# Scan and attention kernel on 8 cores: comparisons of the gate search on GpSimd, and the first score matmul on 128 rows

**Profiler page.** The page is one execution under the profiler, slowest core; times in us unless marked ns, Lnnn a source line. Parts: engine busy times, 40 slices in busy tenths (PEclk is TensorE's granted clock), DMA queues, the critical chain, the costliest instruction groups (busy, mean ns, idle before and its releaser), DMA issues.

```text
span 776.9 us, 17558 instructions; the slowest of 8 cores (774.3 to 776.9 us)
## 1 busy us (share of the span) xinstructions
PE 615.3 (79%) x3947; PEld 475.3 (61%) x3947; DVE 679.0 (87%) x5471; ACT 508.8 (65%) x2167; POOL 296.7 (38%) x588
## 2 busy tenths in 40 slices
PE   4455555788966588886658888589999999999995
PEld 2333433566644356664435666468888888888884
DVE  1999999999999999999999999789778788778765
ACT  2787777677776767777676777446566575565642
POOL 2344352356644235664423567332312303215001
PEclk9999999999999999999999999999999999999997
DMA  4122126000000000000000000000000000000000
GB/s 99 44 68 63 48 68 191 2 2 2 0 2 2 2 2 0 2 2 2 2 0 2 2 2 2 0 1 1 1 1 1 1 2 1 1 1 1 2 1 14
DMA packets 5814, 12.48 MB, mean 16 GB/s; under 512 B 976, under 2 KB 2640, under 8 KB 5584
## 3 DMA queue, kind: packets, MB, share of 16 engines
q1 hardware_dynamic: 5712, 11.37, 5.1%
HBM read 11.10 MB, written 0.26 MB: 15 GB/s over the span
## 4 chain that ended last, share of the span: by engine, by line
PE 48%; DVE 42%; ACT 5%; issue 3%; POOL 1%; DMA 1%; POOLq 0%; DVEq 0%; ACTq 0%
PE bank L1257 8%; PE bank L1543 7%; DVE terms L974 7%; PE bank L1367 6%; PE bank L1570 6%; DVE rz_row L948 5%; DVE k_scores L966 5%; DVE terms L956 4%; DVE coeffs L979 4%; DVE terms L934 4%; PE bank L1348 4%; DVE terms L961 3%; PE bank L1585 3%; PE bank L1584 3%; DVE bank L956 3%
## 5 line engine op out<-in xcount | busy, mean ns | idle before, releaser
L1348 PE MATMUL bank<-base_scores,raw 32*32 32x31 f32 (+15 forms) x896 | 131.7, 231 | 133.2 <-DVE raw L961 117.1
L1348 PEld LDWEIGHTS bank<-base_scores,raw 32*32 32x32 f32 x896 | 79.2, 135 | 207.1 <-DVE raw L961 179.1
L685 ACT ACTIVATE bank<-k_scores,shift 32x32 f32<-32x32 f32 x448 | 139.0, 310 | 77.0 <-DVE k_scores L966 62.3
L692 ACT ACTIVATE k_scores<-bank,rz_row 32x31 f32<-32x31 f32 (+1 forms) x448 | 117.0, 261 | 18.7 <-PE bank L1348 16.9
L974 DVE CUSTOM_DVE_ANT_0 terms<-k_scores,bank,rz_row 32x32 f32<-32x32 f32 x446 | 111.5, 250 | 5.4 <-ACT k_scores L692 5.4
L961 DVE CUSTOM_DVE_ANT_0 terms<-coeffs,bank 32x32 f32<-32x32 f32 x448 | 95.0, 212 | 0.0
L966 DVE SCALAR_TENSOR_TENSOR k_scores<-bank,rz_row,shift 32x1 f32<-32x1 f32 x447 | 92.0, 206 | 0.0
L823 ACT COPY pT<-bank 128x512 f32<-128x512 f32 x64 | 37.5, 586 | 80.1 <-PE bank L1257 78.7
L979 DVE TENSOR_SCALAR coeffs<-raw,rz_row 32x1 f32<-32x1 f32 x448 | 88.3, 197 | 0.1
L934 DVE CUSTOM_DVE_ANT_0 terms<-k_scores,bank 32x32 f32<-32x32 f32 x447 | 84.6, 189 | 0.0
L956 DVE CUSTOM_DVE_ANT_0 terms<-k_scores,bank 32x32 f32<-32x32 f32 x447 | 80.1, 179 | 0.0
(11 more groups left out here) (249 smaller groups left out, 1749.1 us busy)
## 6 DMA issues: line engine op xcount, KB each, us to landing
wraw<-in_wsplit SPq DMA_DIRECT2D x21, 256.0 KB, 2.7
wo<-in_wo SPq DMA_DIRECT2D x1, 4096.0 KB, 16.3
rows<-in_rows SPq DMA_DIRECT2D x1, 320.0 KB, 5.0
xs<-in_x SPq DMA_DIRECT2D x1, 256.0 KB, 2.8
w<-in_w SPq DMA_DIRECT2D x1, 256.0 KB, 5.3
out<-res SPq DMA_DIRECT2D x2, 128.0 KB, 1.9
attn_rows<-in_attn_rows SPq DMA_DIRECT2D x1, 128.0 KB, 4.2
wsel<-in_wsel SPq DMA_DIRECT2D x1, 128.0 KB, 4.2
```

What stands on the lines that cost most here:

```text
L685: nc.scalar.activation(by_slot(e_row[n % 2]), row(m, u), ACT.Exp, bias=shift[:, n % 2:n % 2 + 1], scale=-1.0, accum_out=z_row[n % 2]).then ...
L692: nc.scalar.activation(key_block(m)[:, u, after(u):], column_bank[:, 0:ROWS - after(u)], ACT.Identity, scale=rz_row[:, n % 4:n % 4 + 1]).t ...
L1348: nc.tensor.matmul(column_bank[:, 0:ROWS - after(u)], raw[:, n % 4:n % 4 + 1].to_broadcast([KEYS, KEYS]), base_scores[:, m % 2, after(u):R ...
```

**Timings so far.**

| what | value |
|---|---|
| time, median of 3 runs | 778.89 us (778.21 to 779.56) |
| profiled execution | 778.68 us |
| its span on the slowest core | 776.9 us (cores 774.3 to 776.9) |
| VectorE busy | 679.0 us (87%) |
| TensorE busy | 615.3 us (79%) |
| ScalarE busy | 508.8 us (65%) |
| GpSimd busy | 296.7 us (38%) |
| granted TensorE clock | full from 27 to 745 us |

**Reference program.**

```python
def step(buf, q_i):                                   # 448 steps, each needs the one before
    ki = concat([buf, 0])
    alpha = softmax((q_i * ki) @ w2_w + w2_b)
    v_i = sum(ki * alpha)
    return concat([buf[1:], v_i]), v_i

def _gate(x, Wsel):                                   # 16 heads, 8 experts, for values and for outputs
    s = sigmoid(einsum('bsd,hed->bhse', x, Wsel))
    _, idx = top_k(s, 2)
    return s * one_hot(idx, E).sum(-2)

def _moe_attn(x, ...):
    q, k = rope(x Wq), rope(x Wk)                     # 64 features per head
    v = einsum('bsd,bhse,hedp->bhsp', x, gv, Wv)
    att = softmax(q k^T / sqrt(64))                   # 512 x 512 per head
    o = att @ v
    return einsum('bhsp,bhse,hepd->bsd', o, go, Wo)
```

**Modification.** In the scan, the clamp and the four comparisons per group of 128 tokens move to GpSimd; VectorE keeps the four maxima. On GpSimd a comparison is two instructions, a subtraction and a test for zero. The places of the maxima in the scan are new, and so are the places where GpSimd takes its parts. In the attention, `kh` gets a separate half for each head, is set to zero once by GpSimd, and the first score matmul then runs on all 128 rows, 64 of which meet zeros. ScalarE still copies 64 rows per head. `res` now shares its memory with `probs`, and `kh` is allocated earlier.

```diff
+LARGEST_AT = ((2, 11), (2, 15), (3, 5), (3, 9))
-SEARCH_AT = ((2, 6), (2, 11), (2, 12), (2, 15), (3, 1), (3, 6), (3, 7), (3, 10), (3, 11))
...
+        kh = sb("kh", [P, 2, S], F32R)
...
-        kh = sb("kh", [P, S], F32R)
...
-        res = sb("res", [P, ST, D])
+        res = probs[:, 0, :].rearrange("p (t d) -> p t d", t=ST)
...
             def found(t, i):
-                pool.wait_ge(s["search"], t * SEARCH + i)
+                pool.wait_ge(s["largest_found"], 4 * t + i)
...
+            def equal(out_, x, y):
+                op(out_, x, y, ALU.subtract)
+                return nc.gpsimd.tensor_scalar(out_, out_, 0.0, None, ALU.is_equal)
+
+            def where_largest(x):
+                own.done(equal(candidates_g, x, largest_all))
                 searched(nc.gpsimd.tensor_tensor(candidates_g, candidates_g, rank_all, ALU.mult))
+            def hold_gates(t):
+                pool.wait_ge(s["known_gate"], 3 * t + 1)
+                nc.gpsimd.tensor_scalar(gates, gates, FAR, None, ALU.min).then_inc(s["gates_held"], 1)
+
+            def first_candidates(t):
+                found(t, 1)
+                where_largest(gates_g)
+
             def without_first(t):
-                found(t, 5)
+                found(t, 2)
+                own.done(equal(chosen_g, largest_all, rank_all))
                 op(others, chosen, column(const_four[:], G * E), ALU.mult)
                 searched(nc.gpsimd.tensor_tensor(others, gates, others, ALU.subtract))
+            def second_candidates(t):
+                found(t, 3)
+                where_largest(others_g)
+
             def known_gates(t):
-                found(t, SEARCH)
+                found(t, 4)
+                own.done(equal(others_g, largest_all, rank_all))
                 op(chosen, chosen, others, ALU.add)
...
+                    elif j == 2:
+                        hold_gates(t)
                     elif j == 3:
-                        ranked(t, 7)
+                        second_candidates(t)
...
                     elif j == 2:
-                        ranked(t, 3)
+                        first_candidates(t)
...
             mean_products(FIRST)
+            nc.gpsimd.memset(kh[:].bitcast(F32), 0.0).then_inc(s["kh_cleared"], 1)
...
                 if (j, u) == GATE_LOG:
-                    act.wait_ge(s["search"], t * SEARCH + 1)
+                    act.wait_ge(s["gates_held"], t + 1)
...
-                nc.scalar.copy(kh[qa, :], sk[ka, head, :].bitcast(F32)).then_inc(s["kh_ready"], 1)
+                if m < 2:
+                    act.wait_ge(s["kh_cleared"], 1)
+                nc.scalar.copy(kh[qa, head, :], sk[ka, head, :].bitcast(F32)).then_inc(s["kh_ready"], 1)
...
-            def search(t, i):
-                ...
+            def known_largest(t, i):
+                if i:
+                    dve.wait_ge(s["searched"], 3 * t + i)
                 else:
+                    dve.wait_ge(s["known_gate"], 3 * t + 3)
+                nc.vector.tensor_reduce(largest[:], (gates_g, candidates_g, others_g, candidates_g)[i], AX, ALU.max)\
+                    .then_inc(s["largest_found"], 1)
...
-                        a = halves[head]
                         q = slice(st * P, (st + 1) * P)
-                        nc.tensor.matmul(bank[t % 2][:], sq[a, head, q], kh[a, :], start=True, stop=False)
+                        nc.tensor.matmul(bank[t % 2][:], sq[:, head, q], kh[:, head, :], start=True, stop=False)
```

More of the change, by code:

```diff
@@ L80 @@
 V_TRANSPOSE, V_EXP, V_LOG, V_SIGMOID, X1_STATS, X1_MOMENTS = (0, 2), (0, 4), (0, 8), (0, 9), (0, 12), (0, 13)
+LARGEST_AT = ((2, 11), (2, 15), (3, 5), (3, 9))
 X2_STATS, X2_MOMENTS, X2_TRANSPOSE, XT_COPY = (1, 4), (1, 5), (1, 11), (1, 14)
 LOGITS, GATE_EXP, GATE_LOG, GATE_SIGMOID = (2, 2), (2, 4), (2, 8), (2, 9)
-SEARCH_AT = ((2, 6), (2, 11), (2, 12), (2, 15), (3, 1), (3, 6), (3, 7), (3, 10), (3, 11))
-SEARCH = len(SEARCH_AT)
-PRODUCTS = (3, 5, 7)
 UNITS_FROM = 3
@@ L250, in build @@
         hT = v_all[:].rearrange("p h t d -> p (h t d)")[:, 0:FCH * S].rearrange("p (c s) -> p c s", c=FCH)
-        res = sb("res", [P, ST, D])
+        res = probs[:, 0, :].rearrange("p (t d) -> p t d", t=ST)
         names = """loaded loaded_late loaded_last x_loaded consts
             known_v_mm known_v_exp known_gated known_var known_x1 known_x2 known_x2_mm known_xt known_xt_split
-            known_logits known_gate search search_pool gv_known known_unit_mm known_unit known_values
+            known_logits known_gate gates_held largest_found searched known_unit_mm known_unit known_values
             var rstd dve_own pool_own
@@ L261, in build @@
             x2_ready x2_transposed xtn_ready logits e_gate e_held xhi_ready xlo_ready
-            v_mm qk_mm qk_read vm_ready v_ready qk_ready qk_transposed qk_high kh_ready qk_low
+            v_mm qk_mm qk_read vm_ready v_ready qk_ready qk_transposed qk_high kh_cleared kh_ready qk_low
             s_mm s_max s_exp p_transposed pT_ready o_mm u_ready u_transposed uT_sb uT_low wo_split sum_inverted y_mm yT_ready z_transposed
@@ L479, in _ @@
             rank_all = rank[:].unsqueeze(1).to_broadcast([P, G, E])
-            candidates_g = candidates.rearrange("p (g e) -> p g e", e=E)
+            gates_g, candidates_g, chosen_g, others_g = (x.rearrange("p (g e) -> p g e", e=E)
+                                                         for x in (gates, candidates, chosen, others))
+            largest_all = largest[:].unsqueeze(2).to_broadcast([P, G, E])
             def found(t, i):
-                pool.wait_ge(s["search"], t * SEARCH + i)
+                pool.wait_ge(s["largest_found"], 4 * t + i)
             def searched(ins):
-                ins.then_inc(s["search_pool"], 1)
-            def ranked(t, i):
-                found(t, i)
-                searched(nc.gpsimd.tensor_tensor(candidates_g, candidates_g, rank_all, ALU.mult))
+                ins.then_inc(s["searched"], 1)
+            def equal(out_, x, y):
[3 more added lines that the diff above has]
+                own.done(equal(candidates_g, x, largest_all))
+                searched(nc.gpsimd.tensor_tensor(candidates_g, candidates_g, rank_all, ALU.mult))
+            def hold_gates(t):
[4 more added lines that the diff above has]
+                where_largest(gates_g)
             def without_first(t):
-                found(t, 5)
+                found(t, 2)
+                own.done(equal(chosen_g, largest_all, rank_all))
                 op(others, chosen, column(const_four[:], G * E), ALU.mult)
                 searched(nc.gpsimd.tensor_tensor(others, gates, others, ALU.subtract))
+            def second_candidates(t):
+                found(t, 3)
+                where_largest(others_g)
             def known_gates(t):
-                found(t, SEARCH)
+                found(t, 4)
+                own.done(equal(others_g, largest_all, rank_all))
                 op(chosen, chosen, others, ALU.add)
@@ L994, in _ @@
             rank_g = rank[:].unsqueeze(1).to_broadcast([P, G, E])
-            def search(t, i):
[L999 to L1002, removed]
-                else:
[L1004 to L1017, removed]
+            def known_largest(t, i):
+                if i:
+                    dve.wait_ge(s["searched"], 3 * t + i)
+                else:
+                    dve.wait_ge(s["known_gate"], 3 * t + 3)
+                nc.vector.tensor_reduce(largest[:], (gates_g, candidates_g, others_g, candidates_g)[i], AX, ALU.max)\
+                    .then_inc(s["largest_found"], 1)
             def known_moments_of(written):
@@ L1045, in _ @@
                         known_moments_of(counted)
[L1046 to L1049, removed]
+                    if (j, u) in LARGEST_AT:
+                        known_largest(t, LARGEST_AT.index((j, u)))
             dve.wait_ge(s["loaded_late"], 16 * len(LATE))
@@ L1644, in _ @@
             pe.wait_ge(s["w_split"], NW)
+            pe.wait_ge(s["kh_cleared"], 1)
             queries_keys(0, 0, 0)
```

**Estimate beforehand.** The prediction took TensorE to limit the attention and VectorE the scan. From 778.9 us it took 20 us for the attention (25 less 5 given back) and 6 us for the scan: 752.9 us, stated as 753, range 747 to 762.

**Effect.** The kernel now needs 3.5% less time.

The changed kernel takes 751.85 us (751.06 to 752.19), the kernel before in the same comparison 779.22 us: a ratio of 0.9648, 95% interval [0.9632, 0.9665], 27.4 us less. The forecast was 753 us.

The account below looks back on a forecast made before the run.

Parts of the forecast that it names:

- Step 1: Attention, score matmuls: the pair's 0.39 us excess comes from changing between 128 and 64 rows; removal takes 25 us off TensorE.
- Step 2: Attention: slots with rotations or low parts become bound by VectorE, giving back 5 us, so the gain is 20 us.
- Step 3: Scan: VectorE loses 5.7 us of clamps and comparisons plus 1.3 us, less 1 us for late answers; gain 6 us.
- late answers of GpSimd: Scan: GpSimd's results reach VectorE's dependent maxima late despite four or more steps between; 1 us taken off the gain.
- GpSimd's work: Scan: each comparison becomes two GpSimd instructions of at most 0.72 us, some 6 us per group, fitting its idle time.
- Step 4: Scan, VectorE: one slow comparison of 1.7 us instead of 0.41 us goes too, 1.3 us more gained.
- The total: Whole kernel: 778.9 us less 20 us in the attention and 6 us in the scan gives 752.9 us.
- The rival outcome: Attention gains nothing, rows not causing 0.43 us; scan: GpSimd late, some 3 us per group; 782 us; chance of slower 0.03.

**Why the prediction came out right, and where its terms were off.**

**What made the kernel faster.** The main cause is in the attention: TensorE no longer changes between 128 and 64 rows twice in each of 64 slots. The attention's part alone took 756.3 us against 778.9 us, 22.6 of the 27.4 us; with the whole change but the first score matmul left on 64 rows the kernel took 773.6 us, so the rows alone are worth 21.7 us. Each of the two score matmuls held the chain of waits for 0.43 us, and holds it for 0.23 us now, while TensorE was and is the limit of the stage (on core 3 busy 233.9 of 235 us before, 209.6 of 212 us after).

**Step 1, the price of a score matmul.** The prediction compared two matmuls of the same width, one group on 128 rows throughout (three in 0.70 us) and the pair that mixed 64 and 128 rows (0.86 us for two), and took the excess, 0.39 us, as the price of the change of rows. That was right, and so was putting it on the change and not on the 64 rows: with the 64-row matmul issued twice in a row the second took 0.23 us, the first 0.43 us, and the kernel took 15.1 us more (64 x 0.23 = 14.7 us), not 27. In that run the starts show the price in both directions: from 128 to 64 rows and back, the first matmul behind a change starts about 0.1 us late, and the one after it another 0.1 us. The weight loads show the mechanism. In the kernel before, the weights of the second score matmul (L1585) are loaded 0.43 us behind those of the first (L1584), just when the second matmul itself starts:

```profile
627.06 0.18 PEld L1584 LDWEIGHTS bank<-kh,sq 64*128 64x128 f32 x1
627.49 0.19 PEld L1585 LDWEIGHTS bank<-sk,sq 128*128 128x128 f32 x1 [0.24 <-issue]
627.62 0.57 PEld L1257 LDWEIGHTS bank<-ident,probs 128*128 128x128 f32 x4
```

In the kernel after, the second load (L1591) starts 0.11 us behind the first (L1590), under the running matmul:

```profile
586.71 0.19 PEld L1590 LDWEIGHTS bank<-kh,sq 128*128 128x128 f32 x1
586.82 0.19 PEld L1591 LDWEIGHTS bank<-sk,sq 128*128 128x128 f32 x1
```

The load behind the change started 0.43 us after the load in front of it, the load behind an equal matmul 0.11 us after. The Trainium skill, "TensorEngine Tiling (Array Packing)", section "Key Properties", says that changing the tiling mode drains the engine. The traces agree: the profile gives the form 64*128 to the first score matmul of before and 128*128 to its neighbours, and puts 0.20 us on each change.

**Step 2, what VectorE gives back.** The prediction took 5 us off the 25 us (64 slots x 0.39 us) because slots with rotations or low parts would become bound by VectorE. This term was too large. On core 3 the stage shrank by 23.0 us, so 2.0 us were given back. TensorE's idle time rose from 1.1 us to 2.5 us. The row of the kernel before behind the first of these:

```profile
510.50:745.50 235.00, 233.93 (x1638) 197.75 (x1639) 186.59 (x370) 139.28 (x292) 60.63 (x80) 1.00 0.00 1
```

From the ninth unit to the last the stage went from 204.3 to 184.8 us, on every core within 0.1 us; that is 0.35 us a unit. More than half of the units lost 0.38 us or more, but of each eight one lost only 0.17 us and two 0.3 us. In the one that lost least, the load of weights for the output matmuls (L1550) waits some 0.2 us that it didn't wait before. The profile names no engine for this wait, so it doesn't show whether VectorE is behind it:

```profile
PEld bank L1550 <- issue: 2.2, 9, 0.5
```

The first eight units took 28.3 to 30.0 us in the kernel before, by core, and 26.6 us on all cores of the kernel after; core 3 was the one with 30.0 us. That is why the stage lost 23.0 us there and 21.3 to 22.4 us on the others. VectorE's queue absorbs the heavy slots: its wait for the scores before the row maxima fell from 25.1 to 6.1 us, first the kernel before and then the one after:

```profile
DVE smax L1135 <- PE bank L1585: 25.1, 41, 0.9
```

```profile
DVE smax L1142 <- PE bank L1591: 6.1, 12, 0.5
```

What was read as a coming limit was slack of 25 us that took the shorter slots. Of this slack 6.1 us in 12 waits are left; at what point VectorE would limit the stage, no run shows.

**Step 3, the scan.** Predicted 6 us, measured 5.4 us with the scan's part alone (773.6 us), and 5.2 us between the first and the last column of coefficients with the whole change. The sum was put together from 5.7 us of durations, 1.3 us for one slow comparison, less 1 us for late answers of GpSimd. Its total fits, but two of its terms don't, and their errors partly cancel. A duration is more than an instruction costs on a busy VectorE: the next instruction starts before the end of a wide one. In the kernel before:

```profile
132.74 0.41 DVE L1014 TENSOR_TENSOR ln_tmp<-ln_tmp,largest 128x256 f32<-128x256 f32 x1
133.07 0.15 DVE L948 RECIPROCAL rz_row<-bank 32x1 f32<-32x1 f32 x1
...
126.33 0.28 DVE L1002 TENSOR_SCALAR ln_tmp<-ln_tmp 128x256 f32<-128x256 f32 x1
126.53 0.15 DVE L948 RECIPROCAL rz_row<-bank 32x1 f32<-32x1 f32 x1
```

From start to start a comparison cost 0.34 us and not 0.41, the clamp 0.20 us and not 0.28: 4 x 0.34 + 0.20 = 1.6 us per group of 128 tokens where the prediction had 1.9 us. The steps of the scan got back a little less still. By the starts of the columns of coefficients, the second and the third group became 1.4 us shorter each. The first became 2.3 us shorter: 1.4 us, and the 1.3 us of the slow comparison, less 0.4 us for one late answer (the step with the third maximum took 1.68 us in the first group and 1.26 us in the others). That adds up to the 5.2 us. So the comparisons and clamps were worth 4.3 us and not 5.7, and the late answers cost 0.4 us and not 1.

GpSimd's work was put too low: the prediction took at most 0.72 us for each of the two instructions of a comparison, but the test for zero took 0.85 us. That makes 4 x (0.63 + 0.85) + 0.86 = 6.8 us per group of tokens and not 6 us. GpSimd's idle time took it.

**Step 4, the slow comparison.** The prediction counted its 1.3 us as gone without saying what it was. Moved by two steps in the kernel before, out of the time in which GpSimd's split of weights ran (1.25 us), it took 0.41 us instead of 1.70 us, and the kernel 777.7 us instead of 778.9 us. The wait goes the other way too. Three comparisons of the kernel before started 0.12 us behind a small product on GpSimd (L431, 0.22 us); they took 0.41 us as ever, and the product 0.62 us, their 0.41 us more. In the kernel after, which has no comparison on VectorE, no such product took over 0.23 us:

```profile
L431 POOL TENSOR_TENSOR prod<-base_T,qT x84: 212/217/625, 17.8 to 474.6; 128x16 f32<-128x16 f32 x84
151.15 0.41 DVE L1016 TENSOR_TENSOR ln_tmp<-largest,rank 128x256 f32<-128x256 f32 x1
```

The Trainium skill, "SBUF — State Buffer", section "SBUF: two separate sides", says that VectorE and GpSimd share a port pair under an exclusive lock, which a VectorE instruction with two SBUF inputs needs when GpSimd reads SBUF; the trace agrees in that one of the two instructions was longer by about the time of the other, and that the slow comparison ended 0.29 us after the split. The recorded starts don't show who came first: the slow comparison's stands 0.16 us ahead of the split's. That two inputs are the condition was not tried here.

**The total.** The forecast of 752.9 us came within 1.1 us of the measured 751.85 us, and a part of that is luck. On core 3 the attention's stage gained 3 us more than forecast, and the scan 0.8 us less. The slowest core of the kernel after is another one, core 7, which ended 2.0 us after core 3.

**The rival outcome.** The prediction's strongest way to a slower kernel was that the rows are not the cause of the 0.43 us and that GpSimd comes late, 782 us. Neither happened: with the comparisons moved but the first score matmul on 64 rows the kernel was 5.4 us faster, and with the attention's part alone 22.6 us.

**What to carry to other kernels.**

Compare each matmul on the chain of waits with one of the same width elsewhere in the same trace; where one takes 0.43 us and the other 0.23 us, look at whether the neighbours use the same number of rows, and if the engine is the limit, fill the short operand with zeros rather than switching. For what leaves a saturated VectorE, count from start to start, not durations. An engine's waits for the limiting engine (here 25 us before the row maxima) are the slack that a faster limit can use; where that slack is about as large as the gain, take off little. Here 2 of 25 us were given back, and 5 us were too many.

**What the runs showed of the hardware that was not expected.**

- Each change between 64 and 128 rows costs 0.20 us, in both directions, and the one on the way back is charged to the 128-row matmul.
- On GpSimd the test for zero with one input (128x256) took 0.85 us, the subtraction and the product with two inputs 0.63 and 0.72 us.
- One VectorE comparison of 0.41 us, met by a GpSimd instruction of 1.25 us, lasted 1.70 us; a GpSimd product of 0.22 us, met by such a comparison, lasted 0.62 us.
- In the kernel before, cores 4 and 7 had a granted clock of 0.50 (the level of 1.2 GHz) from 27 to 510 us, and core 3 of 1.00 (2.4 GHz). The scan took 472.9 us on core 4, 473.2 us on core 7 and 473.2 us on core 3: TensorE's clock cost the scan nothing.
- In the kernel before, core 3 has a granted clock of 1.00 from 510 to 520 us, yet a pair of score matmuls held the chain there for 0.72 us each and not for 0.43. Core 0, whose granted clock is 0.55 in this window, shows 0.72 and 0.73 us. What held the pair of core 3 was not isolated:

```profile
516.40 0.72 PE bank L1584
517.12 0.72 PE bank L1585
```

- In the kernel after, core 7 had half the clock (granted 0.50, the level of 1.2 GHz) from 500 to 510 us and 0.72 on average from 510 to 520 us, with TensorE busy for 6.6 of the first 10 us, while core 3 stayed at 1.00 from 505 us on. Core 7 ended at 750.4 us, core 3 at 748.4 us, but the dip is not the cause. Core 7's scan had already ended 1.5 us later (last column of coefficients at 491.1 and 489.6 us), it then came to its first score matmul in 16.0 us against 16.1, and from its first score matmul to its last it took the same 211.6 us. Core 4, with a granted clock of 0.50 in the first of these windows and 0.79 in the second, also took 211.6 us. Why core 7's scan was late was not isolated:

```profile
500.00:510.00 10.00, 6.58 (x21) 4.58 (x20) 8.52 (x21) 5.18 (x10) 0.00 (x0) 0.50 0.00 0
510.00:520.00 10.00, 9.60 (x51) 8.22 (x52) 8.45 (x19) 4.54 (x12) 6.54 (x11) 0.72 0.01 2
```
